# Turned features laid out feature by feature, and a Gram product that reads them with a step of 128 words

## What was changed

The tile of turned features `xt` changes its order from (tile, sample, feature) to (tile, feature, sample). The copies that fill it then write the samples of a feature side by side, where they wrote with a step of 27 words. The Gram product of a sample takes its 27 features, both as weights and as moving operand, with a step of 128 words, where it took 27 words side by side. The first part of layer 1, which reads the dense feature of the samples in the order (s q) -> q s, steps by 4 words, where it stepped by 4 x 27. Numbers, types and counts of instructions stay.

```diff
-        xt = sb("xt", [D, T, P, F])
+        xt = sb("xt", [D, T, F, P])
...
-                dst = xt[:, t, :, f : f + size].rearrange("d b f -> d f b")
+                dst = xt[:, t, f : f + size, :]
                 return copy(dst, bank[:, 0 : size * P].rearrange("d (f b) -> d f b", f=size))
             f, t0 = (1 + which[0], HOT_FROM[which[0]]) if which else (0, 0)
-            return copy(xt[:, t0:, :, f], bank[:, t0 * P :].rearrange("d (t b) -> d t b", b=P))
+            return copy(xt[:, t0:, f, :], bank[:, t0 * P :].rearrange("d (t b) -> d t b", b=P))
...
-                        w, x = w1d[:, n * P : (n + 1) * P], xt[:, t, :, 0].rearrange("d (s q) -> d q s", q=4)
+                        w, x = w1d[:, n * P : (n + 1) * P], xt[:, t, 0, :].rearrange("d (s q) -> d q s", q=4)
...
-                        x = xt[:, t, 4 * s + q, :]
+                        x = xt[:, t, :, 4 * s + q]
                         last = nc.tensor.matmul(p_gram[q * QS : q * QS + F, s * QS : s * QS + F], x, x, start=True, stop=True)
```

## The program it belongs to

```python
e = jnp.stack([tbl_0[ids[:, 0]], ..., tbl_25[ids[:, 25]]], axis=1)      # 512 x 26 x 128
combined = jnp.concatenate([dense[:, None, :], e], axis=1)              # 512 x 27 x 128
interactions = jnp.einsum('bfd,bgd->bfg', combined, combined)
iu, ju = jnp.triu_indices(27, k=1)
z = jnp.concatenate([dense, interactions[:, iu, ju]], axis=1)           # 512 x (128 + 351)
h = jnp.concatenate([z, dense], axis=1)                                 # 512 x 607
h = jnp.maximum(h @ W_top1 + b_top1, 0.0)                               # 512
h = jnp.maximum(h @ W_top2 + b_top2, 0.0)                               # 256
y = h @ W_top3                                                          # 1
```

## Baseline

| | |
|---|---|
| median of three runs | 123.08 us (121.48 to 125.2) |
| profiled execution, its own time | 122.29 us |
| its span | 120.2 us |
| TensorE products busy | 100.7 us (84%), 1527 records |
| TensorE weight loads busy | 69.0 us (57%), beside the products |
| GpSimd busy | 75.2 us (63%) |
| VectorE busy | 60.2 us (50%) |
| ScalarE busy | 53.4 us (44%) |
| DMA | 13.49 MB, mean 112 GB/s |

### One profiled run, no edit

One profiled execution on the slowest core, in us unless ns is written; L12 is line 12 of the kernel. 1 busy time (PEld: TensorE's weight loads), 2 busy tenths in 40 slices (PEclk: granted clock), 3 DMA queues, 4 the chain that ended last, 5 costly groups with the idle time before them and its releaser, 6 DMA issues.

```text
span 120.2 us, 3547 instructions
## 1 busy us (share of the span) xinstructions
PE 100.7 (84%) x1527; PEld 69.0 (57%) x1527; DVE 60.2 (50%) x136; ACT 53.4 (44%) x90; POOL 75.2 (63%) x79
## 2 busy tenths in 40 slices
PE   6908999999999970899959999598996789939993
PEld 2203454545555430236749895497975789738790
DVE  0079897899968803997014623057230443305222
ACT  4016868779798506945506330043530152500320
POOL 0677767777777777778677776777767774000000
PEclk9995999999999999769995999769999679999999
DMA  3799977958999998311121122222212112000000
GB/s 68 224 234 239 270 235 166 232 142 216 271 244 250 251 212 193 104 52 49 49 64 51 48 61 49 64 51 52 63 44 70 51 48 61 0 5 5 5 0 1
DMA packets 7165, 13.49 MB, mean 112 GB/s; under 512 B 2166, under 2 KB 3318, under 8 KB 7150
## 3 DMA queue, kind: packets, MB, share of 16 engines
q1 hardware_dynamic: 4606, 8.28, 28.2%
q0 software_dynamic: 2400, 4.92, 16.6%
q10 hardware_dynamic: 144, 0.07, 0.2%
HBM read 13.26 MB, written 0.00 MB: 110 GB/s over the span
## 4 chain that ended last, share of the span: by engine, by line
PE 58%; DMA 17%; issue 9%; DVE 8%; ACT 5%; SPq 1%; DVEq 0%; ACTq 0%
DMA raw<-table 17%; PE p_h L497 17%; PE p_h L523 16%; PE p_gram L568 11%; PE p_tr L512 6%; PE p_pair L618 3%; PE p_h L618 3%; ACT xt L276 3%; DVE xt L276 2%; DVE onehot L389 2%; DVE rest L398 2%; ACT parts L301 1%; PE p_h L548 1%; DVE parts L420 1%; SPq L228 1%
## 5 line engine op out<-in xcount | busy, mean ns | idle before, releaser
L263 POOL DMA_INDIRECT rows<-table,idx x75 | 75.0, 1000 | 25.4 <-issue 22.6
L497 PE MATMUL p_h<-onehot,parts 125*128 125x512 bf16 (+1 forms) x192 | 42.0, 377 | 7.6 <-DVE onehot L389 4.2
L497 PEld LDWEIGHTS p_h<-onehot,parts 125*128 125x128 bf16 x192 | 18.3, 101 | 29.4 <-issue 12.0
L276 ACT COPY xt<-p_tr 128x512 f32<-128x512 f32 (+2 forms) x15 | 14.6, 1004 | 20.1 <-PE p_tr L512 20.0
L568 PE MATMUL p_gram<-xt 128*27 128x27 f32 x1024 | 13.5, 198 | 7.1 <-issue 6.3
L389 DVE TENSOR_SCALAR onehot<-idb,small 125x512 bf16<-125x512 f16 (+1 forms) x64 | 19.0, 366 | 0.0
L568 PEld LDWEIGHTS p_gram<-xt 128*27 128x27 f32 x1024 | 11.4, 109 | 9.6 <-issue 8.8
L445 DVE STREAM_TRANSPOSE zs<-p_gram 128x864 f32<-128x864 f32 (+4 forms) x10 | 6.4, 687 | 20.8 <-PE p_gram L568 20.8
L398 DVE TENSOR_TENSOR rest<-raw,parts 125x512 f32<-125x512 f32 x16 | 10.4, 687 | 9.0 <-ACT parts L301 9.0
L301 ACT CAST parts<-raw 125x512 bf16<-125x512 f32 x16 | 9.3, 631 | 12.2 <-DMA raw<-table 12.2
L512 PE MATMUL p_tr<-small,rows 128*128 128x128 f32 x75 | 13.4, 308 | 0.8 <-DVE xt L276 0.5
(11 more groups left out here) (33 smaller groups left out, 52.7 us busy)
## 6 DMA issues: line engine op xcount, KB each, us to landing
raw<-table SPq DMA_DIRECT2D x8, 448.0 KB
ids<-hot_ids SPq DMA_DIRECT2D x8, 256.0 KB, 6.3
rows<-table,idx POOLq DMA_INDIRECT x75, 4.0
w1s<-w SPq DMA_DIRECT2D x1, 702.0 KB
w1s<-w SPq DMA_DIRECT2D x1, 512.0 KB
w2s<-w SPq DMA_DIRECT2D x1, 512.0 KB, 13.6
raw<-table SPq DMA_DIRECT2D x8, 52.0 KB
dense_rows<-dense SPq DMA_DIRECT2D x1, 256.0 KB, 9.0
```

The costliest lines, as they stand in the source:

```text
L263: pool.indirect_dma_start(rows[:, t, j - FIRST_GATHERED[0], :], None, tables[TABLES[j]], bass.IndirectOffsetOnAxis(ap=idx[:, t, j : j + 1] ...
L276: return copy(dst, bank[:, 0 : size * P].rearrange("d (f b) -> d f b", f=size))
L497: last = nc.tensor.matmul(p_items[BANKS[n]][:, cols], parts[i % 2][:, j, k, :], onehot[i % 2][:, k, cols], start=j == k == 0, stop=j == 2 ...
```

## Forecast, written ahead of the run

From 57 us on, TensorE was taken to bound the kernel, through waits along its products. 123.1 us plus 6 us for the stepped Gram product minus 1.2 us for copies gave 128 us, range 121.5 to 145 us.

## Measured

Change in run time: +3.3%.

The changed kernel takes 126.23 us (median of four runs, 125.84 to 126.49) beside 122.55 us before (121.48 to 125.2, now four runs): a ratio of 1.033, 95% interval 1.023 to 1.042. It is slower. The profiled execution took 125.84 us, its span 123.9 us against 120.2 us.

The account below looks back on a forecast made before the run.

Parts of the forecast that it names:

- A step doubles TensorE's time: Layer 1 pieces before the change: 232 ns each with the stepped feature against 116 ns with packed pairs.
- A piece goes from 15 to 22 ns, a tile from 3.9 to 5.6 us: Gram product: load and product of 27 columns, with both operands stepped, 256 pieces a tile.
- A part hides in the idle stretch of each product: Gram product: part of the added time disappears into TensorE's idle time within each tile, 1.97 us in the last.
- 1.5 us for each of four tiles, 6 us: Gram product: stepped reads add about 1.5 us in each tile, 6 us to the kernel.
- The floor under the last product: Last gather, issued at 99.9 us, lets the last Gram product start 1 to 2 us sooner at most.
- The copies give 1.2 us: Side-by-side copies into xt: the one before each tile's product gives back 0.3 to 0.6 us; 1.2 us taken off.
- No full recovery in layer 1 from a step of 4 words: Layer 1's dense feature, step cut from 27·4 words to 4: at best 0.9 us gained a tile.
- four column groups share one stepped read: Gram product: a piece takes 49 ns for its moving operand alone, 12.5 us a tile, kernel near 150 us.
- the pieces swallow the step: Gram pieces bound by issue hide the step; with layer 1 at full rate and copies' 1.2 us, kernel ends at 120 us.

## Afterwards

### Why the forecast held and where its steps failed

The main cause of the slower kernel is the step of 512 bytes with which both operands of the Gram product are read. With four words of padding in the layout, a step of 528 bytes and nothing else changed, the ratio to the kernel before falls from 1.033 (1.036 on another chip) to 1.008 and the product's busy time from 27.6 to 17.0 us, against 13.5 us before. The end is later for two reasons: the last tile's product takes 8.06 us instead of 4.44 us, and it starts 0.5 us later, as it now waits for GpSimd's last gather, and the gathers are slowed beside the products of the tiles before it.

- **The forecast** was 128 us, 121.5 to 145 us, slower by over 2% with a chance of 0.67; measured were 126.23 us, 3.3% more than before. Direction and range held. That the time came so close is in part luck: the forecast priced any large step alike, so it would have given the same 128 us for a step of 132 words, where the ratio is 1.008. And errors offset each other: the forecast added 6 us for the product and took off 1.2 us for copies, while in the profiled executions the last tile's product took 3.6 us more, everything ahead of it only 0.5 us more, and what follows 0.4 us less.
- **A step doubles TensorE's time.** The product's busy time did double (13.5 to 27.6 us), but not for this reason. The forecast took the doubling from the layer 1 pieces, which step by 108 words, and held it for a matter of any step. At 132 words the product costs only a quarter more busy time (17.0 us); the rest belongs to 128 words. That one size of step may be much worse than its neighbour was not among the forecast's cases.
- **A piece goes from 15 to 22 ns, a tile from 3.9 to 5.6 us.** Mis-sized at both ends. The 15 ns came from 88 pieces in 1.28 us, but those are only the records that the chain of waits counts. The timeline of the kernel before has 138 in that stretch:

```profile
104.97 1.35 PE L568 MATMUL p_gram<-xt 128*27 128x27 f32 x138
```

That is 9.8 ns a piece. The last tile was busy for 2.54 us, not 3.9 us; the other three, at 3.49 to 3.88 us, were near the forecast's figure. With the step the tiles took 6.7, 6.4, 6.3 and 8.1 us busy, 25 to 32 ns a piece. The last one counts most and cost most. Why it took 8.06 us in two executions and 6.39 and 6.47 us in two others is open.
- **A part hides in the idle stretch of each product.** Right. The last product had an idle stretch of 1.97 us; with one operand stepped 0.4 to 0.6 us of it is left and the kernel is at 0.996 to 1.010 of before; with both it is gone: 5.6 us more of busy time (2.54 to 8.13 us), 2.0 us of it hidden, 3.6 us seen.
- **1.5 us for each of four tiles, 6 us.** Wrong as a sum. The last tile alone added 3.6 us to the end (4.44 to 8.06 us). The first three stretched by 3.8 us together, but from the start of the first product to the start of the last the kernel took only 2.0 us more (49.4 against 47.4 us), a wait of 0.84 us for a gather among them; and as the first product began 1.5 us sooner in the profiled execution, the last began 0.5 us later.
- **The floor under the last product was taken as fixed, and it moves.** The forecast had the last gather at 99.9 us as a limit to gains only. In the changed kernel gathers that are issued beside a stepped product take up to 1.2 us instead of 0.94 us, and 1.79 us when it was run again; the last one is issued at 101.7 us, half of that delay from before the first product. With the same program and 528 bytes as the step no gather beside a product took over 0.95 us, and the last was issued at 100.0 us. With only the last tile's product packed (27 words side by side) the kernel took 1.051 of before, on another chip, the last gather at 103.5 us; with only the first three packed it came to 1.018, beside 1.036 for the changed kernel on one chip. So both ways carry a part: the last tile's own product, and the gathers slowed by the three before it. How much each has varies from execution to execution, and the intervals do not part them cleanly.
- **The copies give 1.2 us.** No gain is measured. Copies of 512 elements went from 1179 to 584 ns on ScalarE and from 1182 to 685 ns on VectorE, but with the product packed in all tiles and these copies kept the kernel took 1.013 of before (1.0005 to 1.025). In that kernel's profile they are gone from the chain of waits, and the last product starts 0.9 us sooner (104.1 against 105.0 us), about as far as the gathers let it.
- **No full recovery in layer 1 from a step of 4 words.** Right: eight pieces took 2.00 us, beside 1.86 to 2.04 us at 108 words. The packed pieces of the same tile take 112 ns each (20 in 2.23 us), a piece at 4 words 250 ns. Why 4 words cost as much here as 108 is not shown.
- **The ways to other outcomes.** That four column groups share one stepped read, at 49 ns a piece, was not seen: the dearest tile took 32 ns a piece. That the pieces swallow the step did not happen at 128 words; at 132 words or with one operand stepped it nearly did (0.996 to 1.010 of before).

### What to carry to other kernels

Before a layout makes TensorE read with a step, look at the step in bytes, and try a padded one: here 512 bytes cost 3.3% and 528 bytes 0.8%, for one edit in one line. Copies half as long gave no gain that could be measured, as the gathers stood close behind them. And when a product is slowed by its reads, look in the timeline at what other engines do beside it: a gather stream or a copy there may be slowed as well and set the end.

### What was not expected of the hardware

- Reads of TensorE with a step of 512 bytes hold up other engines. A ScalarE copy of 128x512 words, 0.59 us beside a packed product, lasted 3.25 us beside such a product, 2.35 us in a second execution of the kernel, 7.03 and 7.92 us in two variants (the latter with the strided write that takes 1.18 us undisturbed); beside the product with 132 words it lasted 0.59 us. With one operand stepped it lasted 1.46 us (moving) or 1.15 us (weights). VectorE was held too: its copy of 1x128 words took up to 3.08 us in the changed kernel, and 4.03 us with only the last tile packed, instead of 0.39 us beside the product of the kernel before. So was GpSimd: a gather's issue took up to 1.86 us (only the last tile packed) instead of 0.94 us. The copy of 7.03 us lasted nearly as long as the product beside it, 7.15 us.
- The stepped reads of weights and of the moving operand each cost (6.9 and 7.0 us of busy time), and both together cost 14.1 us in one execution and 11.6 us in another.
- Which other steps behave like 512 bytes was not tried: one padded step was run (17.0 against 27.6 us of busy time), and it does not show why 512 bytes cost more.
